# Low-key score products of two heads on the two row halves of TensorE, in a decoder layer on eight cores

## The edit

The low-key products take 64 rows each: the even head's in rows 0 to 63, the odd head's in rows 64 to 127, issued in alternation into different PSUM banks, straight from `q_s`. `q_z`, its memset and its four GpSimd copies go. Scores are issued by pairs: even high keys, the four low-key products of both heads, odd high keys; the semaphore for the even unit's scores rises within the low-key group. The orders of TensorE, VectorE and ScalarE follow: a pair's scores, then transposes and outputs of two units; the query split of the second tile moves ahead of the second exponential on ScalarE; weight scans 9 to 12 move ahead of the first `y_copy`. Not shown below: the `q_z` allocation and semaphore go; ScalarE's list before this stage has (normalise, 0) ahead of (w, 18) and ends with scans 9 to 12; VectorE takes (w, 11) ahead of (rot_step, 3) and (row_max, 15) ahead of (x2_stats, 0); VectorE's `pt_copy` takes the halves as an argument.

```diff
@@ -538,11 +538,10 @@
                     pool.wait_ge(qk_rot, u - 1)
                 table = tab[:, 2 * (u // 2), 2 * (u % 2):2 * (u % 2) + 2, :].rearrange("p c t -> p (c t)")
                 pool.tensor_tensor(qk_cos[:, u % 2, :], qk_raw[:, u % 2, :], table, ALU.mult).then_inc(qk_cos_done, 1)
-            odd_keys(slice(DK, 2 * DK), 1)
             pool.wait_ge(qk_rot, 4)
-            pool.memset(raw(q_z[:, :, :, :]), 0.0)
             w_split_lo(13)
             pool.wait_ge(w_lo_pool, 1)
+            odd_keys(slice(DK, 2 * DK), 1)
             pool.tensor_copy(k_e[DK:2 * DK, :, :], raw(k_e[0:DK, :, :])).then_inc(k_dup, 1)
             pool.wait_ge(k_dup, 1)
             w_split_lo(15)
@@ -567,17 +566,9 @@
                 pool.wait_ge(f_in[F_SLOT[n]], 16 * (F_ROUND[n] + 1))
                 pool.tensor_scalar(piece, piece, wq_inv[:, i // NF:i // NF + 1], MAGIC, ALU.mult, ALU.add).then_inc(wf_round_pool, 1)
 
-            for t in range(NT):
-                for j in range(2):
-                    rows = slice(j * DK, (j + 1) * DK)
-                    pool.wait_ge(b_q_hi, 2 * t + j + 1)
-                    pool.tensor_copy(q_z[rows, :, j, t * TT:(t + 1) * TT], raw(q_s[rows, :, j, t * TT:(t + 1) * TT])).then_inc(b_q_z, 1)
-                if t == 0:
-                    pool.wait_ge(b_q_z, 2)
-                    pool.wait_ge(y_half, 1)
-                    pool.memset(raw(b1_row), 0.0).then_inc(b1_zero, 1)
-                    pool.wait_ge(b1_zero, 1)
-            pool.wait_ge(b_q_z, 2 * NT)
+            pool.wait_ge(y_half, 1)
+            pool.memset(raw(b1_row), 0.0).then_inc(b1_zero, 1)
+            pool.wait_ge(b1_zero, 1)
             for i in Q_ON_POOL[:6]:
                 f_quant(i)
             pool.wait_ge(bo_in, 16)
@@ -746,11 +737,11 @@
 
             y_copy(0)
             bv_copy(NST - 2)
-            in_order((f, 9), (y_copy, 1), (f, 10), (q_split, 0), (f, 11), (f, 12), (exp, 0), (exp, 1), (q_split, 1), (f, 13), (exp, 2), (bv_copy, NST - 1),
-                     (f, 14), (exp, 3), (f, 15), (exp, 4), (f_sign, 0), (pt_copy, 3), (exp, 5), (o_copy, 0), (exp, 6), (f_sign, 1),
-                     (pt_copy, 5), (exp, 7), (o_copy, 1), (exp, 8), (f_sign, 2), (pt_copy, 7), (exp, 9), (o_copy, 2), (f_sign, 3), (exp, 10), (f_sign, 4),
-                     (pt_copy, 9), (exp, 11), (o_copy, 3), (exp, 12), (pt_copy, 11), (r_copy, 0), (exp, 13), (f_sign, 5),
-                     (pt_copy, 12), (exp, 14), (f_sign, 6), (f_sign, 7), (pt_copy, 13), (o_copy, 5), (exp, 15), (x2_copy, 0), (pt_copy, 14), (pt_copy, 15), (o_copy, 6), (r_copy, 1))
+            in_order((y_copy, 1), (f, 13), (q_split, 0), (f, 14), (exp, 0), (q_split, 1), (exp, 1), (f, 15), (bv_copy, NST - 1), (exp, 2), (exp, 3),
+                     (exp, 4), (exp, 5), (pt_copy, 3), (f_sign, 0), (o_copy, 0), (exp, 6), (exp, 7), (pt_copy, 5), (f_sign, 1), (o_copy, 1),
+                     (exp, 8), (exp, 9), (pt_copy, 7), (f_sign, 2), (o_copy, 2), (f_sign, 3), (exp, 10), (exp, 11), (pt_copy, 9), (f_sign, 4), (o_copy, 3),
+                     (exp, 12), (exp, 13), (pt_copy, 11), (r_copy, 0), (f_sign, 5), (exp, 14), (pt_copy, 12), (exp, 15), (f_sign, 6),
+                     (pt_copy, 13), (o_copy, 5), (f_sign, 7), (x2_copy, 0), (pt_copy, 14), (pt_copy, 15), (o_copy, 6), (r_copy, 1))
             table(ACT.Gelu)
 
             def x_quant(t):
@@ -1001,20 +994,22 @@
             q_split(0, (0, 1))
             row_max(0)
             row_max(1)
+            pt_copy(0, (0,))
+            q_split(1, (0, 1))
+            pt_copy(0, (1,))
             row_max(2)
-            pt_copy(0)
-            q_split(1, (0, 1))
             row_max(3)
             pt_copy(1)
-            row_max(4)
-            pt_copy(2)
-            for u in range(3, 12):
-                row_max(u + 2)
-                pt_copy(u)
-                if u == 3:
+            for g in range(2, 7):
+                row_max(2 * g)
+                pt_copy(2 * g - 2, (0,))
+                row_max(2 * g + 1)
+                pt_copy(2 * g - 2, (1,))
+                if g == 5:
+                    sums_inverse(0)
+                pt_copy(2 * g - 1)
+                if g == 2:
                     f_mean(1)
-                if u == 9:
-                    sums_inverse(0)
             on_norm(0)
             on_last(0)
             row_max(14)
@@ -1323,21 +1318,31 @@
             queries(0, (2, 3))
             queries(1, (0, 1))
 
-            def cross_scores(u):
-                h, t = UNITS[u]
-                c, j, tile = h // 2, h % 2, slice(t * TT, (t + 1) * TT)
-                keys_hi = (k_e, k_o)[j]
-                if u >= 2:
-                    pe.wait_ge(exp_done, u - 1)
-                if h < 2:
-                    pe.wait_ge(b_q_lo, 2 * t + j + 1)
-                halves = [(P[:TT, score_bank(u) + n, 0:keys.stop - keys.start], keys) for n, keys in enumerate((slice(0, 512), slice(512, SC)))]
-                for out_, keys in halves:
-                    pe.matmul(out_, q_s[:, c, j, tile], keys_hi[:, c, keys], start=True, stop=False)
-                if h < 2:
-                    pe.wait_ge(b_q_z, 2 * t + j + 1)
-                for out_, keys in halves:
-                    m = pe.matmul(out_, q_z[:, c, j, tile], k_lo[:, c, keys], start=False, stop=True)
+            def score_pair_of(g):
+                c, t = GROUPS[g]
+                tile = slice(t * TT, (t + 1) * TT)
+                key_halves = (slice(0, 512), slice(512, SC))
+                def bank(j, n):
+                    return P[:TT, score_bank(2 * g + j) + n, 0:key_halves[n].stop - key_halves[n].start]
+
+                if g >= 1:
+                    pe.wait_ge(exp_done, 2 * g - 1)
+                if c == 0:
+                    pe.wait_ge(b_q_lo, 2 * t + 1)
+                for n, keys in enumerate(key_halves):
+                    pe.matmul(bank(0, n), q_s[:, c, 0, tile], k_e[:, c, keys], start=True, stop=False)
+                if g >= 1:
+                    pe.wait_ge(exp_done, 2 * g)
+                if c == 0:
+                    pe.wait_ge(b_q_lo, 2 * t + 2)
+                for n, keys in enumerate(key_halves):
+                    for j in range(2):
+                        rows = slice(j * DK, (j + 1) * DK)
+                        m = pe.matmul(bank(j, n), q_s[rows, c, j, tile], k_lo[rows, c, keys], start=j == 1, stop=j == 0)
+                        if (n, j) == (1, 0):
+                            m.then_inc(sc_full, 1)
+                for n, keys in enumerate(key_halves):
+                    m = pe.matmul(bank(1, n), q_s[:, c, 1, tile], k_o[:, c, keys], start=False, stop=True)
                 m.then_inc(sc_full, 1)
 
             def transposes(u):
@@ -1397,32 +1402,33 @@
                     m.then_inc(z_full, 1)
 
             pe.wait_ge(k_dup, 1)
-            cross_scores(0)
-            cross_scores(1)
+            score_pair_of(0)
             queries(1, (2, 3))
-            cross_scores(2)
+            context_values(NST - 1, (0,))
             transposes(0)
-            context_values(NST - 1)
-            cross_scores(3)
+            context_values(NST - 1, (1, 2))
+            score_pair_of(1)
             transposes(1)
-            cross_scores(4)
+            score_pair_of(2)
             transposes(2)
             cross_outputs(0, 0)
-            for u in range(3, 12):
-                cross_scores(u + 2)
-                transposes(u)
-                if u == 3:
-                    pe.wait_ge(*pt_copied(2, 1))
-                    weight_sums(1)
-                if u == 11:
+            transposes(3)
+            pe.wait_ge(*pt_copied(2, 1))
+            weight_sums(1)
+            cross_outputs(0, 1)
+            for g in range(3, 7):
+                score_pair_of(g)
+                transposes(2 * g - 2)
+                cross_outputs(g - 2, 0)
+                transposes(2 * g - 1)
+                if g == 6:
                     turned_sums(0)
-                cross_outputs((u - 2) // 2, u % 2)
-            cross_scores(14)
+                cross_outputs(g - 2, 1)
+            score_pair_of(7)
             transposes(12)
             cross_outputs(5, 0)
             residual(0)
             cross_projection(0, range(KC))
-            cross_scores(15)
             transposes(13)
             cross_outputs(5, 1)
             transposes(14)
```

More of the change, by code:

```diff
@@ L150, in build @@
                     [("hq", [128, NT, HC, TT], BF16)],
-                    [("v_c", [ST, NST, D], F32), ("q_s", [128, KC, 2, T], F32R), ("q_z", [128, KC, 2, T], F32R)],
+                    [("v_c", [ST, NST, D], F32), ("q_s", [128, KC, 2, T], F32R)],
                     [("tab", [128, 4, KC, T], F32), ("qk_raw", [128, 2, 2 * T], F32), ("qk_sin", [128, 2, 2 * T], F32),
                      ("qk_cos", [128, 2, 2 * T], F32)])
-        hq, v_c, q_s, q_z = rv["hq"], rv["v_c"], rv["q_s"], rv["q_z"]
+        hq, v_c, q_s = rv["hq"], rv["v_c"], rv["q_s"]
```

(16 more changed lines are left out.)

## The computation

```python
# per core: x [224, 512], ctx [750, 384], float32
x = x + retention(layernorm(x))                 # 8 heads, decay mask, group norm, silu gate
x = x + xattn(layernorm(x), ctx)
x = x + ffn(layernorm(x))                       # 512 -> 2048 -> 512, ternary weights, int8-like activations

def xattn(x, context):                          # 8 heads of 64
    q, k, v = x @ Wq, context @ Wk, context @ Wv
    sim = einsum('ihd,jhd->hij', q, k) * 64 ** -0.5      # [8, 224, 750]
    out = einsum('hij,jhd->ihd', softmax(sim), v)
    return out.reshape(224, 512) @ Wo + bo
```

## Where the time went without the edit

| | |
|---|---|
| time, median of 3 runs | 171.14 us (170.14 to 171.22) |
| profiled execution: its own time, and its span | 171.71 us, 169.8 us |
| spans of the cores in it | 168.1 to 169.8 us |
| PE, DVE, ACT, POOL busy | 161.5, 115.8, 114.5, 68.3 us |
| chain that ended last | PE 77%, DMA 12%, DVE 3%, ACT 3%, SPq 3%, issue 1% |

### Its profile

How to read it: one execution, slowest core, us unless ns; L and a number is a source line. 1 busy time by engine, 2 the same in 40 slices (tenths; PEclk the granted TensorE clock), 3 DMA queues, 4 the chain that set the end, 5 groups by cost and what they waited for, 6 DMA issues and landing times.

```text
span 169.8 us, 3084 instructions; the slowest of 8 cores (168.1 to 169.8 us)
## 1 busy us (share of the span) xinstructions
PE 161.5 (95%) x1116; PEld 131.6 (77%) x1116; DVE 115.8 (68%) x240; ACT 114.5 (67%) x203; POOL 68.3 (40%) x73
## 2 busy tenths in 40 slices
PE   7869999999999999999999999999999999989991
PEld 7768999977899997877779987888885775646660
DVE  0449989999962699678261768866872680798931
ACT  3357596473266767699317999779778376899920
POOL 1830704873759351600021666276243107128400
PEclk9999999999999999999999999999999999999999
DMA  5799989979999999997632787699999001200003
GB/s 85 190 247 363 324 246 281 333 214 227 251 263 317 327 332 302 350 308 260 201 150 46 260 260 230 183 262 316 273 299 327 8 4 24 99 0 0 4 14 94
DMA packets 11711, 35.12 MB, mean 207 GB/s; under 512 B 1848, under 2 KB 3520, under 8 KB 11584
## 3 DMA queue, kind: packets, MB, share of 16 engines
q1 hardware_dynamic: 11664, 34.93, 69.0%
q10 hardware_dynamic: 32, 0.00, 0.0%
HBM read 34.43 MB, written 0.47 MB: 205 GB/s over the span
## 4 chain that ended last, share of the span: by engine, by line
PE 77%; DMA 12%; DVE 3%; ACT 3%; SPq 3%; issue 1%; DVEq 0%
PE psum L72 12%; PE psum L74 11%; PE psum L73 11%; PE psum L1370 7%; PE psum L1357 6%; DMA w_raw<-in_w_split 6%; DMA ctx_raw<-in_ctx_t 5%; PE psum L1336 4%; PE psum L1314 4%; PE psum L1481 4%; PE psum L1395 4%; PE psum L1340 3%; PE psum L1462 2%; PE psum L1474 2%; SPq L405 2%; PE psum L1387 1%
## 5 line engine op out<-in xcount | busy, mean ns | idle before, releaser
L630 ACT ACTIVATE w_hi<-w_raw 128x1024 fp32r<-128x1024 f32 (+1 forms) x18 | 18.4, 1036 | 12.5 <-DMA w_raw<-in_w_split 12.4
L824 DVE TENSOR_TENSOR w_lo<-w_raw,w_hi 128x1024 fp32r<-128x1024 f32 x16 | 20.2, 1274 | 0.7 <-ACT w_hi L630 0.7
L568 POOL TENSOR_SCALAR f_raw<-f_raw,wq_inv 128x1024 f32<-128x1024 f32 x12 | 13.4, 1121 | 18.1 <-DMA f_raw<-in_w_ffn 10.2
L960 DVE TENSOR_REDUCE small<-psum 112x1 f32<-112x750 f32 x16 | 14.9, 935 | 7.2 <-PE psum L1340 7.2
L72 PE MATMUL psum<-xt_hi,w_hi 128*128 128x224 f32 x64 | 17.9, 280 | 0.0
L73 PE MATMUL psum<-xt_lo,w_hi 128*128 128x224 f32 x64 | 17.6, 275 | 0.0
L74 PE MATMUL psum<-xt_hi,w_lo 128*128 128x224 f32 x64 | 17.5, 274 | 0.0
L681 ACT ACTIVATE f_raw<-f_raw 128x1024 f32<-128x1024 f32 x16 | 16.8, 1051 | 0.4 <-DMA f_raw<-in_w_ffn 0.3
L726 ACT ACTIVATE prob<-psum,small 112x750 f32<-112x750 f32 x16 | 14.2, 886 | 3.6 <-DVE small L960 3.4
L685 ACT ACTIVATE w_q<-f_raw,magic 128x1024 bf16<-128x1024 f32 x12 | 13.6, 1146 | 0.0
L1357 PE MATMUL psum<-idn,prob 112*125 112x112 f32 x96 | 13.2, 274 | 0.1
(11 more groups left out here) (177 smaller groups left out, 431.9 us busy)
## 6 DMA issues: line engine op xcount, KB each, us to landing
f_raw<-in_w_ffn SPq DMA_DIRECT2D x28, 512.0 KB, 10.3
w_raw<-in_w_split SPq DMA_DIRECT2D x19, 512.0 KB, 9.0
w_raw<-in_w_ffn SPq DMA_DIRECT2D x4, 512.0 KB, 11.0
tab<-in_xpos SPq DMA_DIRECT2D x2, 896.0 KB, 10.7
dmat<-pw_scr SPq DMA_DIRECT2D x1, 1127.0 KB, 11.0
wq_f<-in_w_split SPq DMA_DIRECT2D x2, 512.0 KB, 12.0
w_raw<-in_w_split SPq DMA_DIRECT2D x6, 128.0 KB, 7.1
ctx_raw<-in_ctx_t SPq DMA_DIRECT2D x3, 188.0 KB, 5.2
```

Source lines behind the costliest of these rows:

```text
L568: pool.tensor_scalar(piece, piece, wq_inv[:, i // NF:i // NF + 1], MAGIC, ALU.mult, ALU.add).then_inc(wf_round_pool, 1)
L630: act.activation(flat(w_hi, n), flat(w_raw, n), ACT.Copy).then_inc(w_hi_done, 1)
L824: dve.tensor_tensor(flat(w_lo, n), flat(w_raw, n), raw(flat(w_hi, n)), ALU.subtract).then_inc(w_lo_dve, 1)
L960: dve.tensor_reduce(negmax[:, t, h:h + 1], score_row(u), AX.X, ALU.max, negate=True).then_inc(max_done, 1)
```

## On the chip

Change in run time: +1.4%.

| | before | after |
|---|---|---|
| time, median of 6 runs each | 170.95 us (170.14 to 171.30) | 172.89 us (172.78 to 174.78) |
| ratio after to before | | 1.0137, 95% interval 1.0101 to 1.0173 |
| profiled execution: its own time, and its span | 171.71 us, 169.8 us | 172.84 us, 171.0 us |
| spans of the cores in it | 168.1 to 169.8 us | 169.9 to 171.0 us |
| PE, DVE, ACT, POOL busy | 161.5, 115.8, 114.5, 68.3 us | 161.0, 115.0, 115.1, 64.8 us |

The account below looks back on a forecast made before the run. The prediction took TensorE as the bound from about 98 to 143 us; -2.8 (halves side by side) + 2.7 (borders) + 1.3 (opening hole) = +1.2 us, on 171.1 us, giving 172.2 us, range 169.3 to 174.6.

Parts of the forecast that it names:

- its other case: Strongest way to the other side: row-half borders free, 2.8 us stay saved, 169.6 us, or 168.8 with opening hole half filled.
- Slower by over 1%: Whole kernel: time rises by more than 1% over the kernel before; chance 0.32.
- within 1%: Whole kernel: time stays within 1% of the kernel before; chance 0.48.
- no idle step from 98 to 143 us: TensorE where the change acts: one matmul group follows another without idle step, so TensorE is the bound.
- Borders cancel the halves: Low-key products: side by side save 0.35 us a pair (2.8 in all), borders cost 0.34 (2.7); pair stays 4.5 us.
- A hole at the opening: Start of stage: pair 2's scores need both exponentials of pair 1, 2.8 us against 1.5 of TensorE work; costs 1.3 us.
- The hole closes: Later pairs: two sets of transposes and outputs between them, 2.7 us more work, so TensorE has no hole.
- GpSimd's copies give nothing: GpSimd's query copies: TensorE did not wait for them, so removing them gives 0 us.
- Nothing for the orders ahead of the stage: Order changes ahead of cross attention: the prediction has no term for them.

## Afterwards

### Why the prediction came out right, and which of its steps did not

**The main cause.** The kernel became slower (172.89 us against 170.95; ratio 1.0137, 1.0101 to 1.0173) because TensorE, which bounds it, stands still in three new places during cross attention, 3.0 us in all, part of which is hidden by an earlier start of that part of the kernel. "Cross attention" is here the stage from the start of its first query matmul to the start of the last transpose of the FFN's input. With the three places closed and the 64-row products kept, it took 61.9 us in place of 64.4 (60.7 before), and the kernel 170.53 us, level with before (ratio 0.9971, 0.9939 to 1.0003), the earlier start making up for the 1.2 us left.

**Direction and size.** Forecast were 172.2 us and +1.2 us (171.1 + 1.2 is 172.3; a slip of 0.1, as in its other case, where 169.6 less half of 1.3 is 168.95 and not 168.8). Measured were 172.89 us, 1.94 us more between the medians and 2.3 us by the ratio. That lies within the range of 169.3 to 174.6 us. "Slower by over 1%", which it became, had been given 0.32, less than the 0.48 of "within 1%". That the chain of waits has no idle step from 98 to 143 us before the change was not quite so: at 102.31 us there is one of 0.10 us, too short to matter.

**Borders cancel the halves: held.** (A unit is one head on one tile of 112 rows, a pair the two units of two neighbouring heads.) The forecast was that two 64-row products side by side save 0.35 us a pair and that entering and leaving the row halves costs 0.16 + 0.18 us. A pair went from 4.50 to 4.51 us. With the low-key products issued twice a group went from 0.52 to 0.87 us, so two products do run at the pace of one; with all 128 rows in the same order the group and the products behind it took 1.03 us against 1.05. The Trainium skill says in TensorEngine Tiling (Array Packing), Key Properties, that changing the tiling mode drains TensorE. The times at the borders agree with that: 0.17 us ahead of the group, 0.18 us behind it.

**A hole at the opening: held.** Forecast were 1.3 us, as the scores of pair 2 need both exponentials of pair 1 while TensorE has only one set of transposes. TensorE waited 0.86 + 0.27 us there. The whole opening, to the scores of pair 3, grew by 14.14 - 12.69 = 1.45 us. With 1.77 us of query matmuls moved into the place, the wait went, at the price of a new one of 0.7 us.

**"The hole closes" for later pairs: failed.** The forecast was that two sets of transposes and outputs between later pairs leave no wait. For the exponentials that held (the 2.7 us of more work that it names are 2.1, as one set of transposes was counted already; 3.6 us against the 2.8 needed). But the bank rotation ends at unit 11, whose transposes take the bank of unit 10's second half, and VectorE now copies that half behind a maximum. TensorE waited 0.9 us. The forecast weighed the exponentials only and not who holds the banks. With that one copy ahead of the maximum the stage fell by 0.8 us.

**"GpSimd's copies give nothing": failed.** The forecast put the removal of GpSimd's copies of the queries at 0 us. TensorE did not wait for them, but they also held a memset of 1.8 us back. It now starts 0.08 us ahead of VectorE's 112 x 512 scaling, which took 2.00 us in place of 0.55, and TensorE waited 1.0 us. With the memset held back the scaling took 0.55 us again and the stage fell from 64.4 to 63.2 us. The Trainium skill, SBUF — State Buffer, "SBUF: two separate sides", describes a port pair shared by GpSimd and VectorE, which for a VectorE operation in a two-port mode goes to whoever starts first, for the whole instruction, while the other blocks. The trace agrees: the memset started first, and the scaling is stretched by 1.45 us where the memset covers 1.72 us of it. That the scaling is in such a mode, no view of a run here shows.

**Nothing for the orders ahead of the stage: failed.** They were given no term. In the profiled executions the cross attention starts 1.95 us earlier (86.25 against 88.2 us); over all runs it is nearer 1.25, as the median core's span grew by 170.45 - 168.0 = 2.45 us and the cross attention by 3.7. As much, 1.3 us, is gained by 50 us, in the retention part: GpSimd's copy of the odd keys no longer runs beside a VectorE addition, which took 3.1 us before and takes 0.6 now, and TensorE no longer waits 0.4 to 1.2 us for the weight's low part behind it. That is read from the rows of eight kernels; no run moved this copy alone. Undoing two moves on ScalarE and VectorE cost 0.5 us in the median core's span and left that stretch as it was; with the memset of the padded queries back, the start did not move (86.2 us).

So the forecast total was near the measured one partly by luck, because misses ran against each other: 0.9 + 1.2 us of loss not seen, about 1.25 us of gain not seen. Put together, 0.1 (pairs) + 1.45 (opening) + 1.2 (memset) + 0.9 (copy) give 3.65 of the 3.7 us that cross attention grew by; less 1.25 that makes 2.4 us. The 1.25 is what is left between two measured growths, so this last step is no test of its own.

### What to carry to other kernels

Half-array products that stand between full-array ones pay at both borders, here 0.35 us, so they must save more than that per group: put several groups behind one border (eight products behind one cost 0.87 us, where four cost 0.52). Placing them next to other half-array products may save a border too; no run tried it. When an operation is removed, ask what stood behind it in its engine's queue: that starts earlier, and may run beside something on the critical path. Moving an operation can free the path in the same way, as the copy of the odd keys did. When scores are issued two at a time, check the reader of every bank again, in the last turns of the loop above all, where the rotation is no longer regular.

### What the runs showed of the hardware

- The cost of a border between full-array and 64-row products is here the same as that between full-array and 64-column ones: 0.17 and 0.18 us against 0.16 and 0.18. It was taken for the forecast from the latter. Transposes behind 64-column products pay it too: 0.84 us against 0.64.
- Two 64-row fp32r products of 512 and 238 columns in different banks run wholly side by side: four more cost 0.35 us, as two full-row ones do.
- A GpSimd memset with no input of its own stretched a VectorE operation from SBUF to SBUF by 1.45 us; a stretch nearly as long as the 1.72 us in which both ran. Started 4.4 us behind the scaling, with the same 1.8 us of work, it stretched nothing. A GpSimd copy of 64 x 3000 elements likewise stretched a VectorE addition of 128 x 448 from 0.6 to 3.1 us, in all 8 cores of the kernel before.
